# First keys shared by two engines, first values in another bank, last channel sums behind the first projections, and two loads swapped

## The chip, the cores and the metric

The kernel runs on one core of one Trainium2 chip. The metric is the device time of one execution in microseconds (us). Before the change three executions took 256.57, 258.16 and 258.94 us; their median is 258.16 us. All data is float32.

## The reference

The input x is 16 images of 64 channels, 16 x 16 pixels. Four blocks follow one another, and each adds its result to its own input: `x = x + block(_gn(x))`, with `_gn` a GroupNorm of 32 groups (two channels each). Cut to what matters:

```
def _gn(v, G=32):                     # mean and variance over 2 channels x 256 pixels
    ((g - m) / jnp.sqrt(s + eps))
x = x + _L0_conv_ref(_gn(x), ...)     # two gated 1x1 convolutions, a projection, then:
    x = x * sigmoid(mlp(avg) + mlp(mx))                          # a gate per channel
    s = concatenate([x.mean(1), x.max(1)]);  x * sigmoid(_conv(s, sa_w, 3))   # a gate per pixel, 7x7
x = x + _L1_conv_ref(_gn(x), ...)     # keys, queries, values as 1x1 projections; three channel
                                      # attentions over a pyramid of two blurs
x = x + _L2_conv_ref(_gn(x), ...)     # a 3x3 convolution, half of its taps masked
x = x + _L3_conv_ref(_gn(x), ...)     # attention: 8 heads of 8 channels, areas of 64 pixels,
                                      # plus a 5x5 depthwise convolution of the values, projection
```

In the last block the keys are `k = scale * (W x) + shift`, and each score is a product of q and k over the 8 channels of one head.

## The kernel before

The 16 images lie in 8 tiles of 128 partitions (two images of 64 channels) by 256 pixels. Two tiles are a pair (j = 0 to 3), and two pairs are a group (g = 0, 1). One Python list, `SCHEDULE`, sets the order of steps; each engine walks through the same list and does its own part of each step, strictly in that order. Group 1 mostly runs some steps behind group 0, so that one group's products cover the other's vector work. Semaphores join the engines: `then_inc` on a producing instruction, `wait_ge` ahead of a consuming one. The places that matter here are these.

**End of the first block.** `tokens4(jj, g)` on TensorE transposes a pair (128 x 128 blocks, line 510), and `map_sums(jj, g)` on VectorE (line 1068) takes from PSUM the sum and the maximum over the channels, four reductions for a pair. `mean4(g)` (line 1078) turns the sums into means and raises `sT_ready`. TensorE's `conv7(g)` (line 525) waits for it, ScalarE's `spatial_gate(g)` takes its tanh (line 1431), TensorE's `add0` (`spread_map`, line 453) spreads the gate over the channels, and VectorE's `add0` applies it (lines 1086 and 1088). Before the change VectorE does `map_sums(1, 1)` and `mean4(1)` at the end of its step `norm(1, 0)`.

The part of the order that this touches is, for all engines, `("norm", 1, 0), ("in1", 0, 0), ("conv7", 1), ("in1", 1, 0), ("add", 0, 1), ("add", 1, 1), ("pyramid", 0), ("norm", 1, 1)`.

**First projections of the second block.** `in1(jj, g)` on TensorE transposes a pair of normalised tiles (line 545), projects the keys (line 548), and then queries and values (line 555). VectorE's `in1` is `keys_max` (line 1101, which waits for the keys' product, and lines 1103 and 1104), `tokens` (1122), `level_max` (1115, 1116) and `queries_sub` (1132). ScalarE's is a copy of the transposes (1444), `exp_keys` (1439, which waits for line 1104), `exp_level` (1459), the copy of the values (1497) and `exp_queries` (1473, which waits for a subtraction on GpSimd, line 1655). `pyramid(g)` (line 567) follows on TensorE when both pairs of a group are through.

**PSUM.** There are eight banks. `claim` hands them out in rings, and makes TensorE wait until the last reader of the bank is done. In the last block the rings are S = [0, 3, 4, 7] for scores, T = [1], M = [5], pos = [6], o = [2] and v0 = [7]. When the last block starts, the last users of banks 1 and 2 are the two halves of the third block's pair 3, which ScalarE's `het_out(1, 1)` (line 1415) reads.

**Start of the last block.** `start3` on TensorE is `keys_values3(0)` (lines 729 and 731) and `queries3(0)` (718). VectorE's `first_keys` (line 1231) reads the keys from PSUM four times, each time with a scale and a shift that are zero outside one head of each quadrant, and so writes four masked copies `km`. ScalarE writes the padded values (1533) and the queries (1523). `scores3(0)` (line 770) waits for all four copies. For later pairs ScalarE does it in two steps: `block3_k` writes `k3`, and `masked_keys` (line 1554) makes each copy. `block3_v(0)` transposes the values (line 742) into bank 5, from which `values_in` (1548) takes them. `keys_values3(1)` claims bank 5 after it. In the steady loop, `probs_T` (line 780) transposes the exponentials that `exp3` (1561) wrote and `probs_out` (1567) copies the result; `softmax_max` and `softmax_in` on VectorE are lines 1261 and 1268.

**Loads.** SyncE issues x's first pair, then `param` (43.5 KB), then the head of `const` (64 KB) with the matrix `pairavg`, then weights. The first use of `pairavg` is the GroupNorm's product on TensorE (line 381).

Of the kernel before, what the change touches and what calls it, by code (L numbers as in the profile page):

```python
# [134 lines left out]
def program(nc, x_in, const_in, weight_in, param_in, out):  # L135
# [11 lines left out]
    with ExitStack() as ctx:  # L147
# [39 lines left out]
        def sm(cols):  # L187
            small_bytes[0] += cols
            assert small_bytes[0] <= 1200
            return small[:, small_bytes[0] - cols:small_bytes[0]]  # L190
# [16 lines left out]
        lmax, lbias = ([sm(NP) for _ in range(3)] for _ in range(2))  # L207
        lsum, lrec = (sm(3 * NP).rearrange("p (t s) -> p t s", t=NP) for _ in range(2))
        pe_w, pe4_w = sm(25), sm(10)
        km_s, km_t = sm(HG), sm(HG)  # L210
        amax, abias, asum, arec = (sm(3 * NP).rearrange("p (t s) -> p t s", t=NP) for _ in range(4))
        qmax, qsum, qrec = (sm(NP * NK * 2) for _ in range(3))
        smax = sb("smax", NT * HEADS).rearrange("p (t h) -> p t h", t=NT)
# [71 lines left out]
        def values_of(t):  # L285
# [24 lines left out]
                 " qmax_ready qsub_ready qexp_ready qrec_ready qsm_ready vb_mm q_mm q_ready "  # L310
                 "lT_mm lT_ready l_mm  a_mm ctxT_ready "
                 "amax_ready arec_ready att_ready cw_mm mix_ready y1out_mm  "
                 "het_mm q3_mm q3_ready kv3_mm k3_ready km_ready kms_ready v3_ready flat_ready va_mm va_ready pe_mm acc_ready acc_step low_product low_ready "
                 "s_mm smax_ready ssub_ready e3_ready e3T_mm e3T_ready o_mm orec_ready ob_ready oT_mm opp_ready "
                 "y3out_mm xt_ready yout_ready dve_small").split()
        S = {n: sem(n) for n in names}
# [4 lines left out]
         qmax_ready, qsub_ready, qexp_ready, qrec_ready, qsm_ready, vb_mm, q_mm, q_ready,  # L321
         lT_mm, lT_ready, l_mm, a_mm, ctxT_ready,
         amax_ready, arec_ready, att_ready, cw_mm, mix_ready, y1out_mm,
         het_mm, q3_mm, q3_ready, kv3_mm, k3_ready, km_ready, kms_ready, v3_ready, flat_ready, va_mm, va_ready, pe_mm, acc_ready, acc_step, low_product, low_ready,
         s_mm, smax_ready, ssub_ready, e3_ready, e3T_mm, e3T_ready, o_mm, orec_ready, ob_ready, oT_mm, opp_ready,
         y3out_mm, xt_ready, yout_ready, dve_small) = (S[n] for n in names)

# [19 lines left out]
        def claim(pe, key, sem_of_reader, value, kind="bulk"):  # L347

            n = ring[kind][claimed[kind] % len(ring[kind])]
            claimed[kind] += 1  # L350
            if n in reader:
                pe.wait_ge(*reader[n])
            reader[n] = (sem_of_reader, value)
            where[key] = n
            return n
# [5 lines left out]
        def _(pe):  # L361
# [359 lines left out]
            def keys_values3(j, kind):  # L721

                pe.wait_ge(xn_ready[j // 2], 3 * NG + 2 * (j % 2) + 2)
                at_k = claim(pe, ("k3", j), *((k3_ready, j) if j else (km_ready, HG)), "M")
                at_v = claim(pe, ("v3", j), v3_ready, j + 1, kind)
                src = xn3[:, 2 * j:2 * j + 2, :].rearrange("p t n -> p (t n)")
                for b in range(2):
                    own, other = (slice(C * s, C * s + C) for s in (b, 1 - b))
                    mm(bank(at_v)[other, :], wt("vW")[own, own], src[own, :], start=True, stop=True,
                       tile_position=(C * b, C * (1 - b)))  # L730
                    last = mm(bank(at_k)[own, :], wt("kW")[own, own], src[own, :], start=True, stop=True,
                              tile_position=(C * b, C * b))
                last.then_inc(kv3_mm, 1)
# [95 lines left out]

            scores3(0)  # L830
            het(1, 1, 6, 9)
            block3_v(0, "M")
            pe.wait_ge(diag_ready, 3)
            for w in range(NT):
                t, r = divmod(w, 4)
# [36 lines left out]
        def _(dve):  # L872
# [65 lines left out]
            def norm(l, g):  # L938
                if l == 0:
                    for t in range(NG * g, NG * (g + 1)):  # L940
                        gn_stats(0, t, x_loaded[t // 2], 16)
                    gn_aggr(0, g)
                    if g == 0:
                        dve.wait_ge(param_loaded, 16)
                        v.tensor_scalar(bn_ve, par("v"), 1e-5, None, ALU.add).then_inc(bn_ve_ready, 1)
                    gn_variance(0, g)
                    gn_coefs(0, g)
                    c = slice(NG * g, NG * (g + 1))
                    v.tensor_tensor(xmean[:, c], gn_d[0][:, c], gn_rs[0][:, c], ALU.mult).then_inc(xmean_ready, 1)
                    for t in range(NG * g, NG * (g + 1)):  # L950
                        gn_apply(0, t, xn0[:, t, W:W + HW])
                elif l == 1 and g == 0:

                    gn_variance(1, 0)
                    map_sums(0, 1)
                    gn_coefs(1, 0)
                    for t in range(NG):
                        gn_apply(1, t, xn1[:, t, :])
                    map_sums(1, 1)
                    mean4(1)  # L960
                elif l == 1:
                    later_norm(1, g, lambda t: xn1[:, t, :])
                elif l == 2:
                    gn_variance(2, g)
                else:

                    dve.wait_ge(y1out_mm, NP)
                    later_norm(3, g, lambda t: xn3[:, t, :])
# [53 lines left out]
            def later_weights():  # L1022

                dve.wait_ge(w_late, 16)
                dve.wait_ge(const_loaded, 16)
                v.tensor_tensor(w0br, par("w0"), par("br"), ALU.mult).then_inc(bias_ready, 1)
                for at, of in ((km_s, bn_s), (km_t, bn_t)):
                    v.tensor_scalar(at, cst("headmask"), of[:, BNK:BNK + 1], None, ALU.mult).then_inc(kms_ready, 1)
                v.tensor_reduce(hb_sum, par("hb"), X_AXIS, ALU.add).then_inc(bias_ready, 1)
                v.tensor_tensor(wr_s, wt("Wr"), wt("w0_row"), ALU.mult).then_inc(row_ready, 1)  # L1030

# [37 lines left out]
                    last.then_inc(sT_part, 1)  # L1069

            def conv7(g):
                if g == 0:
                    mean4(0)

            def mean4(g):
                dve.wait_ge(sT_part, 4 * (g + 1))
# [148 lines left out]

            def first_keys():

                dve.wait_ge(kms_ready, 2)
                dve.wait_ge(kv3_mm, 1)
                for h in range(HG):  # L1230
                    v.tensor_scalar(km[:, 0, :, h, :], bank(where[("k3", 0)]).rearrange("p (t m) -> p t m", t=8),
                                    km_s[:, h:h + 1], km_t[:, h:h + 1], ALU.mult, ALU.add).then_inc(km_ready, 1)

            def positions(j):

# [111 lines left out]
        def _(act):  # L1347
# [200 lines left out]
                    a.activation(dst[:, :, :, hh, 0:8], src[:, :, :, hh, :], ACT.Copy).then_inc(va_ready, 1)  # L1548

            def masked_keys(j, h):  # L1550
                act.wait_ge(k3_ready, j)
                if j >= 2:
                    act.wait_ge(s_mm, 8 * (j - 1))
                a.activation(km[:, j % 2, :, h, :], k3[:, j % 2, :, :],
                             ACT.Copy, scale=cst("headmask")[:, h:h + 1]).then_inc(km_ready, 1)
# [13 lines left out]
            def start3():  # L1569
                block3_v(0)  # L1570
                block3_q(0)

            steps = {"gate": gates, "taps": taps_out, "conv": input_gate, "y1": silu1, "y2": silu2, "y3": silu3,
                     "mlp2": channel_gate, "h4T": second_scaled, "conv7": spatial_gate, "in1": in1, "pyramid": pyramid_out,
# [138 lines left out]
        @block.sync  # L1713
        def _(sp):
            def load_x(j):
                sp.dma_start(X[:, 2 * j:2 * j + 2, :], x_dram[:, 2 * j:2 * j + 2, :]).then_inc(x_loaded[j], 16)

            load_x(0)
            sp.dma_start(param, param_in).then_inc(param_loaded, 16)
            head = const_at["pairavg"][1]  # L1720
            sp.dma_start(const[:, 0:head], const_in[:, 0:head]).then_inc(pairavg_loaded, 16)
            cut = weight_at["K7"][0]
            sp.dma_start(weight[:, 0:cut], weight_in[:, 0:cut]).then_inc(w_early, 16)
            load_x(2)
            load_x(3)
            sp.dma_start(const[:, head:const_n], const_in[:, head:const_n]).then_inc(const_loaded, 16)
            sp.dma_start(weight[:, cut:weight_n], weight_in[:, cut:weight_n]).then_inc(w_late, 16)

            def shifted_values(j):
                sp.wait_ge(v3_ready, j + 1)  # L1730
                if j >= 2:
                    sp.wait_ge(pe_mm, j - 1)
                for c in range(4):
                    for s in range(PE_ROWS):
                        rows = v_pad[32 * c:32 * c + 32, 2 * j:2 * j + 2, :, :].rearrange("p t y x -> p (t y x)")
                        sp.dma_start(v4[32 * s:32 * s + 32, j % 2, c, 0:V4_COLS], rows[:, 20 * s:20 * s + V4_COLS]).then_inc(v4_ready[j % 2], 16)

            sp.wait_ge(x_ready[1], NP)
            shifted_values(0)
            shifted_values(1)  # L1740
            shifted_values(2)
            for t in range(NP):
                if t % 2 == 0 and t // 2 + 3 < CH:
                    shifted_values(t // 2 + 3)
                sp.wait_ge(yout_ready, t + 1)
                for q in range(2):
                    sp.dma_start(out_dram[t // 2, t % 2, q], yout[C * q:C * q + C, t % 4, :]).then_inc(stored[t % 4], 16)
            for r in range(4):
                sp.wait_ge(stored[r], 32 * NP // 4)
# [158 lines left out]
```

## Time and profile before

| | |
|---|---|
| three executions | 256.57, 258.16, 258.94 us |
| the profiled execution | 255.24 us, its span 253.1 us |
| mean granted TensorE clock | 0.971 of full speed |
| busy share of the span (averages over stages with different limits) | TensorE 86%, VectorE 69%, ScalarE 56%, GpSimd 35% |
| DMA | 11.84 MB, mean 47 GB/s |

The span runs from the first to the last instruction; the execution's own time has about 2.1 us around it. In the rows, PE is TensorE's matmul, PEld its weight load, DVE is VectorE, ACT is ScalarE, POOL is GpSimd and SP is SyncE. L12 is line 12 of the kernel.

### The profile page before, as it was taken

To read this page: it belongs to the slowest core of one execution; us is meant where nothing else is said; L and a number is where in the kernel's file an instruction comes from. 1 tells how busy PE (TensorE), PEld (TensorE's weight loads), DVE (VectorE), ACT (ScalarE), POOL (GpSimd) and SP (SyncE) were. 2 spreads that over 40 slices of the span, in tenths; PEclk is the share of its full clock that TensorE was granted. 3 is DMA by queue.
4 is the path that set the end of the run, shared out by engine and by line. 5 is a ranking of instruction groups with operands and counts; after the bars stand their busy time and mean duration, and the time that the engine had idled before them with its cause. 6 is when DMAs were issued, how large, how long until landed. Compare 5 with 4: busy or idle time off the path is not lost. (4 is left out here: it accounts for less than half of the span.)

```text
span 253.1 us, 6515 instructions
## 1 busy us (share of the span) xinstructions
PE 216.8 (86%) x2522; PEld 143.5 (57%) x2522; DVE 173.8 (69%) x483; ACT 142.5 (56%) x352; POOL 87.5 (35%) x94
## 2 busy tenths in 40 slices
PE   7889798768499888998969899569979999999992
PEld 7646575536485575497757564344544564555471
DVE  3664524265889398077989628749599499969953
ACT  8324268844077469789840113588678668644530
POOL 7440000000111113111001104459989918999000
PEclk9997889979999999999997999999999999999999
DMA  6930000000000000000000001566115303530002
GB/s 171 408 129 3 1 3 1 3 0 0 3 0 0 4 0 0 0 4 3 3 0 4 3 3 25 123 146 149 30 31 122 87 3 90 139 73 3 23 22 62
DMA packets 6190, 11.84 MB, mean 47 GB/s; under 512 B 1552, under 2 KB 3728, under 8 KB 5904
## 3 DMA queue, kind: packets, MB, share of 16 engines
q1 hardware_dynamic: 5888, 11.17, 16.4%
q8 instruction: 20, 0.33, 0.6%
q10 hardware_dynamic: 272, 0.26, 0.3%
q14 instruction: 10, 0.08, 0.1%
HBM read 4.48 MB, written 1.05 MB: 22 GB/s over the span
## 5 line engine op out<-in xcount | busy, mean ns | idle before, releaser
L1626 POOL TENSOR_TENSOR small<-small 128x4 f32<-128x4 f32 x8 | 8.2, 1023 | 101.1 <-DVE small L910 101.1
L1694 POOL TENSOR_SCALAR region<-v_pad,small 128x512 f32<-128x512 f32 x20 | 31.9, 1602 | 0.0
L1561 ACT ACTIVATE region<-region 128x512 f32<-128x512 f32 x32 | 20.1, 629 | 12.1 <-DVE region L1268 12.1
L1261 DVE TENSOR_REDUCE smax<-psum 128x8 f32<-128x512 f32 x32 | 21.8, 681 | 7.0 <-PE psum L770 7.0
L1567 ACT ACTIVATE region<-psum 128x512 f32<-128x512 f32 x32 | 19.0, 593 | 13.5 <-PE psum L780 13.3
L780 PEld LDWEIGHTS psum<-const,region 128*128 128x128 f32 x128 | 13.5, 140 | 18.9 <-issue 13.9
L1268 DVE TENSOR_TENSOR region<-psum,smax 128x512 f32<-128x512 f32 x32 | 22.1, 690 | 1.0
L780 PE MATMUL psum<-const,region 128*128 128x128 f32 x128 | 20.7, 284 | 1.8 <-ACT region L1561 1.0
L1699 POOL TENSOR_TENSOR region<-region 128x512 f32<-128x512 f32 x16 | 20.4, 1278 | 1.3
L798 PE MATMUL psum<-region 128*64 128x18 f32 x512 | 20.7, 213 | 0.2 <-DVE region L1280 0.2
L798 PEld LDWEIGHTS psum<-region 128*64 128x64 f32 x512 | 17.6, 137 | 5.8 <-issue 5.8
L752 PE MATMUL psum<-region,w 128*32 128x512 f32 x136 | 18.7, 618 | 0.0
L1415 ACT ACTIVATE X<-psum,small 128x256 f32<-128x256 f32 x8 | 3.4, 471 | 24.9 <-PE psum L704 24.9
L704 PE MATMUL psum<-xn_pad,weight 64*64 64x256 f32 x288 | 17.2, 378 | 0.0
L891 DVE BATCH_NORM_STATS2 small<-X 128x6 f32<-128x256 f32 x32 | 12.3, 420 | 6.3 <-DMA X<-x 3.0
L367 PE MATMUL psum<-zeros 128*128 128x128 f32 x72 | 14.9, 367 | 1.0 <-DVE zeros L930 1.0
L1444 ACT ACTIVATE region<-psum 128x512 f32<-128x512 f32 x20 | 11.0, 626 | 7.1 <-PE psum L545 7.1
L367 PEld LDWEIGHTS psum<-zeros 128*128 128x128 f32 x72 | 12.8, 266 | 3.0 <-issue 1.8
L1255 DVE SCALAR_TENSOR_TENSOR xn_pad<-v_pad,small,xn_pad 128x256 f32<-128x256 f32 x24 | 14.3, 635 | 0.0
L567 PE MATMUL psum<-region,const 128*128 128x512 f32 x32 | 14.2, 597 | 0.0
L704 PEld LDWEIGHTS psum<-xn_pad,weight 64*64 64x64 f32 x288 | 10.7, 132 | 5.1 <-issue 1.1
L770 PE MATMUL psum<-region 32*64 32x256 f32 x256 | 9.0, 386 | 4.5 <-DVE region L1268 3.7
(181 smaller groups left out, 471.0 us busy)
## 6 DMA issues: line engine op xcount, KB each, us to landing
region<-v_pad SPq DMA_DIRECT2D x64, 90.0 KB, 2.2
weight<-weight_in SPq DMA_DIRECT2D x1, 1504.0 KB, 11.7
const<-const_in SPq DMA_DIRECT2D x1, 1042.0 KB, 8.6
out<-xn_pad SPq DMA_DIRECT2D x16, 64.0 KB, 2.0
X<-x SPq DMA_DIRECT2D x3, 256.0 KB, 6.3
weight<-weight_in SPq DMA_DIRECT2D x1, 694.0 KB, 6.1
X<-x ACTq DMA_DIRECT2D x1, 256.0 KB, 3.6
const<-const_in SPq DMA_DIRECT2D x1, 64.0 KB, 4.0
```

Of the source, the lines that this page charges most:

```text
L367: mm(bank(n, 256, 384), zeros, zeros, start=True, stop=True)
L704: last = mm(bank(where[("het", j, b)], 0, HW)[C * p:C * p + C, :], hetW[rows, tap, :], xn_pad[rows, 2 * j + p, dy:dy + W, dx:dx + W], star ...
L752: last = mm(bank(n)[32 * c:32 * c + 32, :], w4[:, c % 2, dx, :], v4[:, j % 2, c, :].rearrange("p (t y x) -> p t y x", t=2, y=20)[:, :, 0:W ...
L780: last = tr(bank(n, q * 128, (q + 1) * 128), e3[:, w % NE, q * 128:(q + 1) * 128], ident)
L798: last = mm(dst[half, a2, 1 - b, h:h + 2, :].rearrange("p h e -> p (h e)"), e3T[:, w % NE, at + 64 * c:at + 64 * c + 64], values_of(t)[:, ...
L1255: v.scalar_tensor_tensor(out=a, in0=v_pad[:, t, dy:dy + W, 4:4 + W], scalar=pe_w[:, 5 * dy + 4:5 * dy + 5], in1=a, op0=ALU.mult, op1=ALU.a ...
L1261: v.tensor_reduce(smax[:, w, :], src, X_AXIS, ALU.max).then_inc(smax_ready, 1)
L1268: v.tensor_tensor(s_sub[:, w % NE, :].rearrange("p (h m) -> p h m", h=HEADS), src, smax[:, w, :].unsqueeze(2).broadcast_to([P, HEADS, AP_] ...
L1561: a.activation(e3[:, u % NE, :], s_sub[:, u % NE, :], ACT.Exp, scale=HD ** -0.5).then_inc(e3_ready, 1)
L1567: a.activation(e3T[:, u % NE, :], bank(where[("e3T", u)]), ACT.Copy).then_inc(e3T_ready, 1)
L1694: g_.tensor_scalar(total if i == 0 else part, win, w_i, None, ALU.mult).then_inc(low_product, 1)
L1699: g_.tensor_tensor(total, total, part, ALU.add).then_inc(low_ready, 1)
```

## The change

VectorE's `first_keys` reads the keys from PSUM once and writes `k3`, waits for that, and makes two of the four masked copies from SBUF; ScalarE makes the other two at the end of `start3`. The small tensors `km_s` and `km_t`, the two instructions that filled them and their semaphore go. The first values are transposed into bank 2 (ring o) instead of bank 5 (ring M). VectorE does `map_sums(1, 1)` and `mean4(1)` in its step `conv7(1)`, behind `in1(0, 0)`, instead of in `norm(1, 0)`. SyncE issues the head of `const` ahead of `param`.

```diff
-        km_s, km_t = sm(HG), sm(HG)
...
             def keys_values3(j, kind):
-                at_k = claim(pe, ("k3", j), *((k3_ready, j) if j else (km_ready, HG)), "M")
+                at_k = claim(pe, ("k3", j), k3_ready, j + 1, "M")
...
             scores3(0)
             het(1, 1, 6, 9)
-            block3_v(0, "M")
+            block3_v(0, "o")
...
                     for t in range(NG):
                         gn_apply(1, t, xn1[:, t, :])
-                    map_sums(1, 1)
-                    mean4(1)
...
-                for at, of in ((km_s, bn_s), (km_t, bn_t)):
-                    v.tensor_scalar(at, cst("headmask"), of[:, BNK:BNK + 1], None, ALU.mult).then_inc(kms_ready, 1)
...
             def conv7(g):
-                if g == 0:
-                    mean4(0)
+                if g == 1:
+                    map_sums(1, 1)
+                mean4(g)
...
             def first_keys():
-                dve.wait_ge(kms_ready, 2)
                 dve.wait_ge(kv3_mm, 1)
-                for h in range(HG):
-                    v.tensor_scalar(km[:, 0, :, h, :], bank(where[("k3", 0)]).rearrange("p (t m) -> p t m", t=8),
-                                    km_s[:, h:h + 1], km_t[:, h:h + 1], ALU.mult, ALU.add).then_inc(km_ready, 1)
+                v.tensor_scalar(k3[:, 0, :, :].rearrange("p t m -> p (t m)"), bank(where[("k3", 0)]),
+                                bn_s[:, BNK:BNK + 1], bn_t[:, BNK:BNK + 1], ALU.mult, ALU.add).then_inc(k3_ready, 1)
+                dve.wait_ge(k3_ready, 1)
+                for h in range(2):
+                    v.tensor_scalar(km[:, 0, :, h, :], k3[:, 0, :, :], cst("headmask")[:, h:h + 1], None, ALU.mult)\
+                        .then_inc(km_ready, 1)
...
             def masked_keys(j, h):
-                act.wait_ge(k3_ready, j)
+                act.wait_ge(k3_ready, j + 1)
...
             def start3():
                 block3_v(0)
                 block3_q(0)
+                masked_keys(0, 2)
+                masked_keys(0, 3)
...
             load_x(0)
-            sp.dma_start(param, param_in).then_inc(param_loaded, 16)
             head = const_at["pairavg"][1]
             sp.dma_start(const[:, 0:head], const_in[:, 0:head]).then_inc(pairavg_loaded, 16)
+            sp.dma_start(param, param_in).then_inc(param_loaded, 16)
```

## Rows read from the trace of the kernel before

**Rows 1.** Timeline, 68 to 74 us: start, duration, engine, line, tiles, count, idle before.
```profile
68.06 1.38 DVE L926 TENSOR_SCALAR region<-X,small 128x256 f32<-128x256 f32 x4
...
69.34 1.02 PE L548 MATMUL psum<-region,weight 128*128 128x512 f32 x2
69.36 1.41 DVE L1068 TENSOR_REDUCE sT<-psum 128x4 f32<-128x256 f32 x4
...
70.80 0.23 DVE L1078 TENSOR_SCALAR sT<-sT 128x128 f32<-128x128 f32 x1
70.94 0.68 DVE L1101 TENSOR_REDUCE small<-psum 128x2 f32<-128x512 f32 x1
...
72.08 1.08 PE L525 MATMUL psum<-weight,sT 128*32 128x128 f32 x32
...
73.45 0.68 DVE L1132 TENSOR_REDUCE small<-region 128x8 f32<-128x512 f32 x1
```

**Rows 2.** Timeline, 74 to 86 us, up to the pyramid and the next mean.
```profile
74.64 0.69 DVE L1101 TENSOR_REDUCE small<-psum 128x2 f32<-128x512 f32 x1 [0.51 <-PE psum L548]
...
75.64 0.23 DVE L1104 TENSOR_SCALAR small<-small,param 128x2 f32<-128x2 f32 x1
...
76.46 0.48 ACT L1439 ACTIVATE region<-psum,small 128x256 f32<-128x256 f32 x1
...
78.28 7.13 PE L567 MATMUL psum<-region,const 128*128 128x512 f32 x16
...
85.57 0.16 DVE L908 TENSOR_TENSOR small<-small,psum 128x4 f32<-128x4 f32 x1 [2.88 <-PE psum L381]
```

**Rows 3.** Busy time in single microseconds, then granted clock, DMA share, GB/s.
```profile
56.00:57.00 1.00, 1.00 (x5) 0.35 (x2) 0.28 (x1) 0.80 (x3) 0.00 (x0) 0.50 0.00 0
...
64.00:65.00 1.00, 0.00 (x0) 0.00 (x0) 0.97 (x3) 0.00 (x0) 0.00 (x0) 1.00 0.00 0
```

**Rows 4.** TensorE's timeline, 48 to 69 us: one product at either clock.
```profile
50.84 1.08 PE L482 MATMUL psum<-region,weight 128*64 128x256 f32 x8
53.87 0.95 PE L510 MATMUL psum<-const,region 128*128 128x128 f32 x4 [1.94 <-DVE region L1058]
54.75 1.98 PE L482 MATMUL psum<-region,weight 128*64 128x256 f32 x8
```

**Rows 5.** DMA issues (KB each, us to landing).
```profile
const<-const_in SPq DMA_DIRECT2D x1, 64.0 KB, 4.0
param<-param_in SPq DMA_DIRECT2D x1, 43.5 KB, 3.3
```

**Rows 6.** Timeline around 5 us.
```profile
5.29 0.36 DVE L899 BATCH_NORM_AGGREGATE small<-small 128x2 f32<-128x6 f32 x4
...
5.84 0.56 PE L381 MATMUL psum<-small,const 128*128 128x8 f32 x2 [0.59 <-DMA const<-const_in]
```

**Rows 7.** Timelines of single engines, 155 to 177 us.
```profile
158.29 1.12 PE L770 MATMUL psum<-region 32*64 32x256 f32 x32 [0.70 <-issue]
...
160.80 0.66 PE L742 MATMUL psum<-const,region 128*128 128x128 f32 x4
...
164.65 0.61 PE L729 MATMUL psum<-region,weight 64*64 64x512 f32 x1 [1.57 <-issue]
...
155.22 2.97 DVE L1231 TENSOR_SCALAR region<-psum,small 128x512 f32<-128x512 f32 x4
...
176.70 1.00 DVE L926 TENSOR_SCALAR region<-X,small 128x256 f32<-128x256 f32 x1
...
156.17 0.78 ACT L1523 ACTIVATE region<-psum,small 128x512 f32<-128x512 f32 x1 [0.23 <-PE psum L718]
160.99 0.84 ACT L1415 ACTIVATE X<-psum,small 128x256 f32<-128x256 f32 x2 [4.05 <-PE psum L704]
...
164.58 0.60 ACT L1567 ACTIVATE region<-psum 128x512 f32<-128x512 f32 x1
...
168.94 1.32 ACT L1554 ACTIVATE region<-region,const 128x512 f32<-128x512 f32 x2
```

More of the change, by code:

```diff
@@ L312, in program @@
                  "amax_ready arec_ready att_ready cw_mm mix_ready y1out_mm  "
-                 "het_mm q3_mm q3_ready kv3_mm k3_ready km_ready kms_ready v3_ready flat_ready va_mm va_ready pe_mm acc_ready acc_step low_product low_ready "
+                 "het_mm q3_mm q3_ready kv3_mm k3_ready km_ready  v3_ready flat_ready va_mm va_ready pe_mm acc_ready acc_step low_product low_ready "
                  "s_mm smax_ready ssub_ready e3_ready e3T_mm e3T_ready o_mm orec_ready ob_ready oT_mm opp_ready "
@@ L323, in program @@
          amax_ready, arec_ready, att_ready, cw_mm, mix_ready, y1out_mm,
-         het_mm, q3_mm, q3_ready, kv3_mm, k3_ready, km_ready, kms_ready, v3_ready, flat_ready, va_mm, va_ready, pe_mm, acc_ready, acc_step, low_product, low_ready,
+         het_mm, q3_mm, q3_ready, kv3_mm, k3_ready, km_ready, v3_ready, flat_ready, va_mm, va_ready, pe_mm, acc_ready, acc_step, low_product, low_ready,
          s_mm, smax_ready, ssub_ready, e3_ready, e3T_mm, e3T_ready, o_mm, orec_ready, ob_ready, oT_mm, opp_ready,
```

## The prediction

> **What bounds the kernel now.** I read the page's busy shares first: TensorE 86%, VectorE 69%, ScalarE 56%. No engine is full, so a part is worth what it does to the wait that ends last in its own stretch. The page's chain of waits covers only the last 36 us, where the change touches nothing, so I read timelines around the four places instead. At 68 to 74 us [rows 1] TensorE runs without a gap: keys' product, query and value products, and at 72.08 the 7x7 convolution of group 1 (line 525). Its input was ready at 70.80 + 0.23 = 71.03, so the convolution waited for TensorE and not for VectorE: a slack of 1.05 us. At 74 to 86 us [rows 2] ScalarE's exponentials of the second pair release the last spread of the gate, and the pyramid follows at 78.28 and keeps TensorE for 7.13 us. VectorE then sat idle for 2.88 us until TensorE's next GroupNorm mean. So this stretch goes at TensorE's pace, and a later start of the pyramid is a later everything.
>
> **The change part by part.** The sum is made on the profiled execution, 255.24 us (span 253.1 and 2.1 around it). The median of the three runs is 2.9 us above it, so I carry the difference over to the median.
>
> *Channel sums behind the first projections.* The sums and their mean take VectorE from 69.36 to 71.03: 1.67 us [rows 1]. After the change they stand behind `keys_max`, `tokens`, `level_max` and `queries_sub`, which took from 70.94 to 73.45 + 0.68 = 74.13, 3.19 us [rows 1]. These cannot use all of the freed time: `keys_max` waits for the keys' product, which ends at 69.34 + 1.02 = 70.36 [rows 1], and VectorE is through with the normalised tiles at 68.06 + 1.38 = 69.44. So VectorE idles for 0.9 us, starts at about 70.40, ends `queries_sub` at 73.59 (0.54 earlier), and has the means at 73.55 + 1.67 = 75.2. TensorE walks through its list strictly in order: it is through with `in1(0, 0)` at 72.1, the next step is `conv7(1)`, and everything else stands behind. It waits to 75.26: idle for 3.2 us, against none now.
>
> What follows, at the same durations: the convolution starts 3.18 us later (75.26 for 72.08), and so do the second pair's keys and VectorE's `keys_max` on them (74.64 becomes 77.82). VectorE's last bias (75.64 + 0.23 = 75.87) becomes 79.05. ScalarE took it up only at 76.46, behind its own queue; now it waits and starts at 79.10. That is 2.64 us later; 0.5 us of the shift is taken up there [rows 2]. The exponentials release the last spread of the gate and with it the pyramid, so 78.28 becomes 80.92. VectorE's part of `add0` moves by about 3.2 us, and that eats into the 2.88 us for which it waited at 85.57 while that wait itself moves out by 2.64: still covered. Term: +2.64 us. What is gained, ScalarE's first exponentials 0.5 us earlier, ends in front of TensorE, which waits.
>
> *The clock.* The granted clock falls to half (1.2 of 2.4 GHz) at some places: a slice around 56 us has 0.50 [rows 3], after TensorE had waited 1.94 us [rows 4]. A slice without any product, at 64 us, kept 1.00 [rows 3], so a wait of that size can go either way. None in this stretch is as long as the new one. Eight products of line 482 took 1.08 us at full and 1.98 us at half clock [rows 4], so work doubles nearly. From 75.26 to the end of the second keys there is 2.5 us of TensorE work (72.08 to 74.6, as `keys_max` began at 74.64 [rows 1, 2]). All of it at half clock costs +2.5, none +0; the fall may also come inside the wait and be partly over when work resumes. I take half of it, +1.2, which is near the 0.90 us that the product of line 482 lost, and keep 0 and 2.5 as bounds.
>
> The Trainium skill (TensorE: Matmul & The Clock Gate, "HAM oscillation — how this bites in real kernels") says that a long enough wait of TensorE throttles the clock again, so that the burst behind it starts cold. By it the term is surely above zero; by the slice at 64 us alone it might be zero.
>
> *Head of `const` ahead of `param`.* From issue to landing the load takes 4.0 us, `param` 3.3 us [rows 5]. TensorE had been idle for 0.59 us when the load of `const` released the mean's product at 5.84, and VectorE had its statistics at 5.29 + 0.36 = 5.65 [rows 6]. With the load one issue earlier the product can start at about 5.7: a gain of 0.13 us at most. `param` lands an issue later; VectorE needs it for one small instruction that it does while it waits for the mean's product. Term: -0.1, bounds -0.13 and +0.2.
>
> *First keys.* Now: four reads of PSUM on VectorE, 155.22 to 158.19, and the scores start at 158.29 [rows 7]. After: one read, to 155.96 (2.97 / 4 = 0.74), then two from SBUF. A 128x256 one from SBUF took 1.38 / 4 = 0.345 [rows 1], so at most 0.70 for 512 columns, and VectorE is done by 157.4. ScalarE finishes the queries at 156.17 + 0.78 = 156.95 and then makes two copies of the kind of line 1554, 1.32 us for two: 158.27 [rows 7]. The scores wait for both engines, so they start 0.08 us later than now, or up to 0.1 earlier where instructions overlap. Term: 0. VectorE's freed 0.8 us lies in front of its wait for the scores. The two removed instructions at 25.7 us stood ahead of an idle VectorE: 0.
>
> *First values in bank 2.* The transposes started at 160.80; now they wait for ScalarE to read the third block's last half from bank 2, to 160.99 + 0.84 = 161.83: up to 1.0 us later. In return `keys_values3(1)` no longer waits for `values_in` to leave bank 5, a wait of 1.57 us on TensorE [rows 7]. But behind it stands `probs_T(1)`, whose bank is read by ScalarE's copy at 164.58 + 0.60 = 165.18 [rows 7], and that copy stands behind `values_in`, which now starts some tenths later. What is left is about 0.1. Bounds: -1.57 (the whole wait gone) and +1.0. Term: -0.05.
>
> **Sum:** 2.64 + 1.2 - 0.1 + 0 - 0.05 = +3.7 us: 258.9 for the profiled execution, and 261.9 on the median. As the typical run is slower than the profiled one and may already hold a half-clock stretch near this place, I take 0.3 off: 261.6.
>
> **Rivals.**
> *The clock holds.* The wait comes but stays at full clock, as the slice at 64 us did: +2.64 - 0.15 = +2.5, 260.7. Against it: the wait is longer than the one of 1.94 us after which the clock fell.
>
> *The ports.* VectorE's keys from SBUF run beside GpSimd's copy and taps. A VectorE instruction of the kind that took 0.345 us took 1.00 at 176.70, beside GpSimd work [rows 1, 7]. At +0.65 on each of two keys VectorE ends at 158.7 instead of 158.19: +0.5 on the forecast, 262.1. The Trainium skill (SBUF — State Buffer, "Who interferes with whom") has a rule for it: of a VectorE instruction in a two-port mode and a GpSimd one, the second to issue blocks until the first is done. By it the keys' delay is a whole GpSimd instruction.
>
> *The freed bank pays.* This one ends on the other side: not slower. If ScalarE delivers `values_in` early enough, the 1.57 us of idle TensorE in front of `keys_values3(1)` go entirely, the second GroupNorm mean and the second scores come that much earlier, and with 0.7 from the wait in front of the first scores (idle 0.70) it gives -2.3. It needs the channel sums to cost little too: where the clock holds, 2.5 - 2.3 = +0.2, 258.4. It decides where `probs_T(1)` starts before 164.2. Against it: ScalarE's queue there is full, and bank 2 comes free later than bank 5 did.
>
> *The sums do not move.* If the convolution's start were set by something else than VectorE, the first part would cost nothing: -0.15 in all, 258.0. The order of the steps speaks against it.
>
> **How the numbers follow.** Forecast 0.57; clock holds 0.22; ports 0.06; freed bank 0.10; sums cost nothing 0.05. The range takes in the forecast with its clock bounds (260.4 less a little to 263.2) and the holding clock with the runs' own spread below; it leaves out the last two cases: 258.9 to 263.4. About 1% (2.6 us) is what a measurement of this kernel can tell from no change. Slower by more: nearly all of the forecast and of the ports, and a third of the holding clock, 0.66. Within 1%: the rest of those and most of the last two, 0.29. Faster by over 1%: 0.05.
>
> **What would show it.** Right: in the new trace line 1068's last four reductions stand behind line 1132; TensorE is idle for about 3.2 us in front of the second group of line 525, released by line 1078; the pyramid's first product comes 2.6 to 4.3 us later; a stretch of clock 0.5 lies at 74 to 79 us; the scores of the last block start within 0.1 us of where they did after their GroupNorm; line 729's second group has lost its idle time, and line 381's second product in it has not come earlier. Wrong: TensorE without a gap there, or a shift in front of the pyramid that is gone by its end.

## The result, and the profile after

The change made the kernel slower. Over 20 executions of each kernel the median went from 257.18 to 259.66 us; the ratio is 1.0126, with a 95% interval of 1.0078 to 1.0174, so about 3.2 us; the medians are 2.5 us apart (ratio 1.0096), the means over all 20, 256.80 and 259.56 us, 2.8 us. The prediction's figure was 261.6 (+3.4 on the median that it started from), its range 258.9 to 263.4. The comparison leaves out executions more than 1.5% above the fastest of the same kernel, and since TensorE's clock spreads each kernel over 6 us or more, I give medians of all executions beside the ratios below.

The profiled execution took 259.81 us, with a span of 258.0 us. Cut at three places that both traces have, the spans compare like this:

| stretch | before | after | difference |
|---|---|---|---|
| start to the first transposes of the second block | 68.85 | 66.83 | -2.02 |
| from there to the pyramid | 9.43 | 14.53 | +5.10 |
| from there to the last block's first scores | 80.01 | 79.91 | -0.10 |
| from there to the end | 94.81 | 96.73 | +1.92 |

The second line is where the channel sums moved. The timeline of the changed kernel there (start, duration, engine, line, tiles, count, idle before and what ended it; line 544 is the transposes, 547 the keys' product, 1097 `keys_max`, 1128 `queries_sub`, 1063 the sums, 1074 their mean, 524 the 7x7 convolution, 1437 `exp_keys`, 566 the pyramid, 907 the first step behind the next GroupNorm mean):

```profile
66.83 0.66 PE L544 MATMUL psum<-const,region 128*128 128x128 f32 x4 [1.38 <-DVE region L925]
...
67.33 1.02 PE L547 MATMUL psum<-region,weight 128*128 128x512 f32 x2
...
68.39 0.69 DVE L1097 TENSOR_REDUCE small<-psum 128x2 f32<-128x512 f32 x1 [0.96 <-PE psum L547]
...
70.90 0.68 DVE L1128 TENSOR_REDUCE small<-region 128x8 f32<-128x512 f32 x1
...
71.50 1.41 DVE L1063 TENSOR_REDUCE sT<-psum 128x4 f32<-128x256 f32 x4
...
72.94 0.23 DVE L1074 TENSOR_SCALAR sT<-sT 128x128 f32<-128x128 f32 x1
...
73.27 1.94 PE L524 MATMUL psum<-weight,sT 128*32 128x128 f32 x32 [3.14 <-issue]
...
79.25 0.47 ACT L1437 ACTIVATE region<-psum,small 128x256 f32<-128x256 f32 x1 [2.36 <-DVE small L1100]
...
81.36 7.13 PE L566 MATMUL psum<-region,const 128*128 128x512 f32 x16
...
88.65 0.16 DVE L907 TENSOR_TENSOR small<-small,psum 128x4 f32<-128x4 f32 x1 [2.25 <-PE psum L380]
```

Against [rows 1] VectorE idles 0.96 us for the keys' product, the sums stand behind line 1128, and TensorE, which had no gap here, is idle for 3.14 us in front of the convolution. The profile writes "issue" for that gap and names no releaser; VectorE's line 1074, for which the convolution waits, ended 0.1 us before it started. The convolution then takes 1.94 us instead of 1.08, and ScalarE's exponentials, which had stood behind ScalarE's own queue [rows 2], wait 2.36 us for VectorE. The busy times of that stretch (engines' busy time, then the granted clock, DMA share and GB/s) show why the rest is slow too:

```profile
71.00:72.00 1.00, 0.00 (x0) 0.00 (x0) 1.00 (x3) 0.97 (x4) 0.34 (x1) 1.00 0.00 0
72.00:73.00 1.00, 0.00 (x0) 0.00 (x0) 0.97 (x4) 0.86 (x4) 0.71 (x1) 0.62 0.00 0
73.00:74.00 1.00, 0.73 (x16) 0.76 (x20) 0.17 (x1) 0.37 (x1) 0.00 (x0) 0.50 0.00 0
...
78.00:79.00 1.00, 1.00 (x6) 1.00 (x6) 0.93 (x3) 0.00 (x0) 0.00 (x0) 0.50 0.00 0
```

The clock fell inside the wait and stayed at half, 1.2 GHz, until 79. (In each row stand the stretch, its length, the busy times of TensorE, its weight loads, VectorE, ScalarE and GpSimd, then the three others.) The last block of the changed kernel, one engine after the other (line 1225 writes the keys, 1229 and 1552 make the masked copies, 769 is the scores, 741 the first values' transposes, 779 the probabilities' transposes):

```profile
161.27 1.12 PE L769 MATMUL psum<-region 32*64 32x256 f32 x32 [0.68 <-issue]
...
164.97 0.63 PE L741 MATMUL psum<-const,region 128*128 128x128 f32 x4 [1.11 <-ACT X L1413]
...
168.71 0.63 PE L779 MATMUL psum<-const,region 128*128 128x128 f32 x4 [1.62 <-ACT region L1565]
...
171.51 2.01 PE L769 MATMUL psum<-region 32*64 32x256 f32 x32 [2.06 <-DVE region L1266]
...
158.18 0.78 DVE L1225 TENSOR_SCALAR region<-psum,small 128x512 f32<-128x512 f32 x1
159.00 1.27 DVE L1229 TENSOR_SCALAR region<-region,const 128x512 f32<-128x512 f32 x2
...
159.85 1.32 ACT L1552 ACTIVATE region<-region,const 128x512 f32<-128x512 f32 x2
```

From the first keys' instruction to the scores it takes 161.27 - 158.18 = 3.09 us; before, 158.29 - 155.22 = 3.07 [rows 7]. From the first scores to the second it is 10.24 us against 10.22. The wait of 1.57 us in front of the second keys [rows 7] has gone, and 1.62 us stand in front of the next transposes in its place.

### The profile page after: what moved, and what is told of

Its sections match the earlier page's. It is cut to its first block and busy times, and to the rows that moved or that the text cites. A ratio compares the mean times of both kernels' runs of the same rounds, so it can differ in the third digit from the quotient of the medians.

```text
span 258.0 us, 6513 instructions
## 1 busy us (share of the span) xinstructions
PE 215.9 (84%) x2522; PEld 142.5 (55%) x2522; DVE 173.0 (67%) x480; ACT 143.8 (56%) x354; POOL 88.4 (34%) x94
## 2 busy tenths in 40 slices
DMA packets 6190, 11.84 MB, mean 46 GB/s; under 512 B 1552, under 2 KB 3728, under 8 KB 5904
## 3 DMA queue, kind: packets, MB, share of 16 engines
HBM read 4.48 MB, written 1.05 MB: 21 GB/s over the span
## 5 line engine op out<-in xcount | busy, mean ns | idle before, releaser
L1253 DVE SCALAR_TENSOR_TENSOR xn_pad<-v_pad,small,xn_pad 128x256 f32<-128x256 f32 x24 | 15.0, 663 | 0.0
L366 PE MATMUL psum<-zeros 128*128 128x128 f32 x72 | 12.8, 327 | 1.0 <-DVE zeros L929 1.0
L769 PE MATMUL psum<-region 32*64 32x256 f32 x256 | 9.9, 418 | 3.5 <-DVE region L1266 2.8
L366 PEld LDWEIGHTS psum<-zeros 128*128 128x128 f32 x72 | 10.9, 230 | 2.6 <-issue 1.5
```

The lines of the kernel that those rows point to most:

```text
L366: mm(bank(n, 256, 384), zeros, zeros, start=True, stop=True)
L1253: v.scalar_tensor_tensor(out=a, in0=v_pad[:, t, dy:dy + W, 4:4 + W], scalar=pe_w[:, 5 * dy + 4:5 * dy + 5], in1=a, op0=ALU.mult, op1=ALU.a ...
```

## The experiments

My theory was that the loss is the delay of 2.64 us that comes of the wait in front of the convolution, plus what the clock adds, and that the other parts come to nothing. The main rival put the loss into the last block, where the changed kernel shows a stretch at half clock.

**The sums back in their old place, all else changed.**

```diff
+                    map_sums(1, 1)
+                    mean4(1)
...
-                if g == 1:
-                    map_sums(1, 1)
-                mean4(g)
+                if g == 0:
+                    mean4(0)
```

> The changed kernel with one part undone: VectorE does map_sums(1, 1) and mean4(1) in norm(1, 0) again; the shared first keys, the other bank and the swapped loads stay. Theory (the sums behind the projections make TensorE wait in front of conv7(1), all else is near zero): TensorE's gap of 3.1 us there is gone, norm mean of group 0 to pyramid start is 12.5 to 12.8 us again instead of 17.6, and the time is that of the kernel before within 0.3%, so ratio 0.997 to 1.003. Rival (the cost sits in the last block, where a half-clock stretch lies at 171 to 175 us in the changed kernel): ratio stays near 1.012 and the gap's removal is taken up later.

Measured: ratio 0.999 (0.9946 to 1.0034), median 255.78 us of 12 executions against 256.55.

```profile
68.87 0.66 PE L544 MATMUL psum<-const,region 128*128 128x128 f32 x4 [1.38 <-DVE region L925]
...
72.10 1.08 PE L524 MATMUL psum<-weight,sT 128*32 128x128 f32 x32
...
78.29 7.13 PE L566 MATMUL psum<-region,const 128*128 128x512 f32 x16
```

From the first transposes to the pyramid it is 9.42 us, and the convolution has no gap in front of it. The loss was in this part; the other parts together lie within the interval, 0.5% faster to 0.3% slower. The expectation counts the same stretch from the product of the GroupNorm's mean, some 3.2 us earlier: 78.29 - 65.66 = 12.63 us here and 81.36 - 63.62 = 17.74 in the changed kernel.

**The sums moved, and nothing else.**

> The kernel before with only the sums moved behind the first projections. Theory: the whole loss, ratio 1.010 to 1.018, and TensorE idle for 3.1 us in front of conv7(1). Rival (the loss is shared with the last block's parts): ratio 1.000 to 1.006.

Measured: ratio 1.0013 (0.9919 to 1.0106), which is in the rival's range and not in the theory's; but one execution took only 253.38 us, and the ratio rests on three of the twelve. The median of all 12 is 259.91 us against 256.55, 1.3% more, and the mean 259.20 against 256.59, 2.6 us more. So the times alone do not decide here, and the trace has to. TensorE's timeline:

```profile
66.62 0.66 PE L545 MATMUL psum<-const,region 128*128 128x128 f32 x4 [1.38 <-DVE region L926]
...
73.05 1.08 PE L525 MATMUL psum<-weight,sT 128*32 128x128 f32 x32 [3.13 <-issue]
...
78.69 7.13 PE L567 MATMUL psum<-region,const 128*128 128x512 f32 x16
```

The same wait of 3.13 us, but the convolution takes 1.08 us: here the clock held. From the first transposes to the pyramid it is 12.07 us, 2.64 more than the 9.43 before. That is the term of the prediction to the hundredth. The changed kernel's 14.53 us is 2.46 more again: that is the clock's part in that execution.

**The gap filled.** In the changed kernel, with zeros multiplied ahead of the wait:

```diff
-                if g == 0:
-                    keep_clock(n, 2)
+                keep_clock(n, (2, 11)[g])
```

> The changed kernel with eleven products of zeros (about 2.9 us of TensorE work, on columns nobody reads) in the gap in front of conv7(1); they end before the sums are there. Theory: the wait itself stays (2.64 us up to the pyramid) and the clock no longer falls there, so from the first L544 product to the pyramid 12.1 us instead of 14.5 (before: 9.4), and the ratio to before is about 1.009 to 1.011, some 0.4 to 0.9% under the changed kernel's profile. Rival (the clock costs nothing on the median, as other executions keep it anyway): the ratio stays at 1.012 to 1.014. Rival (the clock falls all the same, as zeros don't count as activity): half clock at 73 to 79 us as in the changed kernel.

```profile
69.52 2.62 PE L366 MATMUL psum<-zeros 128*128 128x128 f32 x22
72.77 1.08 PE L523 MATMUL psum<-weight,sT 128*32 128x128 f32 x32 [0.63 <-DVE sT L1073]
...
78.40 7.13 PE L565 MATMUL psum<-region,const 128*128 128x512 f32 x16
```

TensorE is busy for 2.62 of the 3.1 us, the releaser now reads VectorE's mean, the clock held, and the stretch is 12.02 us. Ratio 1.0101 (1.0035 to 1.0166), median 258.68 of 6. So the wait delays the pyramid whether TensorE idles or multiplies zeros. The 0.25% below the changed kernel's ratio lies within both intervals: the clock's mean share isn't shown by time. Nor is it shown that the zeros held the clock, since it held without them in the run above.

**The sums midway.** Only `keys_max(0)` ahead of them:

```diff
-                if g == 1:
-                    map_sums(1, 1)
-                mean4(g)
+                if g == 0:
+                    mean4(g)
...
                 keys_max(j)
+                if j == 0:
+                    map_sums(1, 1)
+                    mean4(1)
                 tokens(j)
```

> The changed kernel with the sums and their mean placed behind keys_max(0) alone, ahead of tokens, level_max and queries_sub. VectorE then has the means about 1.9 us earlier than in the changed kernel. Theory: TensorE waits 1.2 to 1.4 us in front of conv7(1) instead of 3.1, the clock mostly holds, from the first L544 product to the pyramid 10.0 to 10.3 us (before 9.4, changed 14.5), ratio 1.001 to 1.005. Rival (any move behind the projections costs the same, because ScalarE's queue and not the length of the wait decides): ratio 1.010 or more.

```profile
67.52 0.66 PE L544 MATMUL psum<-const,region 128*128 128x128 f32 x4 [1.38 <-DVE region L925]
...
71.98 1.08 PE L524 MATMUL psum<-weight,sT 128*32 128x128 f32 x32 [1.15 <-issue]
...
78.00 7.13 PE L566 MATMUL psum<-region,const 128*128 128x512 f32 x16
```

A wait of 1.15 us and 10.48 us to the pyramid: +1.05. So the loss grows with what stands ahead of the sums, 0, 1.05 and 2.64 us for waits of 0, 1.15 and 3.13. It is a bit over the 10.3 that I expected, the wait a bit under 1.2. The times do not fit: the ratio is 0.9886 (0.9800 to 0.9972), which neither theory nor rival forecast. It rests on two of six executions, of 253.08 and 253.40 us; the median of the six is 257.60, and one took 393 us. I take the stretch from this run and nothing from its times.

**The bank.** All four profiles with the first values in bank 2 had a half-clock stretch around 170 us, and the two without had none, so I suspected the bank edit. First both parts undone, then the bank edit alone:

```diff
-            block3_v(0, "M")
+            block3_v(0, "o")
```

> The changed kernel with two parts undone: the channel sums are in norm(1, 0) again and the first values are transposed into bank 5 again. Left are the shared first keys and the swapped loads. All four kernels with the values in bank 2 showed a half-clock stretch at about 167 to 177 us, the two with bank 5 did not. Theory A (the bank edit moves TensorE's work away from the waits of 1.6 and 2.1 us around the second mean and so brings the clock fall there): here no half-clock stretch at 165 to 178 us, the second scores' product takes 1.1 us, and the time is 1 to 1.5 us under that of e1_sums_back, so ratio to before 0.990 to 0.996. Theory B (the falls there are chance): the ratio is that of e1_sums_back, 0.997 to 1.000, and the stretch may or may not lie there.

> The kernel before with only the first values moved to bank 2. Theory A: idle of 1.57 us in front of the second keys goes and 1.6 us come in front of the second transposes; second scores within 0.1 us of where they were after the first scores, but a half-clock stretch at 166 to 177 us; ratio 1.002 to 1.008. Theory B: ratio 0.998 to 1.002, no clock fall there more often than in the kernel before.

The first gave six executions from 250.67 to 487 us, ratio 0.9868 (0.9733 to 1.0003): inconclusive, as it takes in both forecasts. Its profile is as theory A has it, full clock from 139 to 250 us and the second scores in 1.12 us. The second: ratio 1.0004 (0.9944 to 1.0065), median 257.15 of 12 against 256.91. Yet its profile has the stretch at half clock, 166 to 177 us, and TensorE's gaps are those of the changed kernel:

```profile
161.47 0.63 PE L742 MATMUL psum<-const,region 128*128 128x128 f32 x4 [1.11 <-ACT X L1415]
165.20 0.63 PE L780 MATMUL psum<-const,region 128*128 128x128 f32 x4 [1.61 <-ACT region L1567]
...
168.02 2.02 PE L770 MATMUL psum<-region 32*64 32x256 f32 x32 [2.06 <-DVE region L1268]
```

**Other gaps filled.** The four half-clock stretches in the first 136 us of the kernel before each follow a wait, of 1.26, 1.50, 1.94 and 1.14 us. On top of the kernel with both parts undone:

```diff
-                    keep_clock(n, (9, 4, 2, 0)[l])
+                    keep_clock(n, (9, 4, 5, 0)[l])
...
+                if (i, g) == (0, 1):
+                    keep_clock(GATE_BANKS[0], 4)
...
-                if i == 0 and g == 0:
-                    keep_clock(n, 1)
+                if (i, g) in ((0, 0), (1, 0)):
+                    keep_clock(n, (1, 5)[i])
...
-                if j == 0:
-                    keep_clock(n, 3)
+                if j < 2:
+                    keep_clock(n, (3, 6)[j])
...
+                if t == 4:
+                    keep_clock(n, 4)
```

> As e5_no_sums_no_bank, with more products of zeros in four gaps of TensorE in the first 135 us (4 in front of the second gates, 5 in front of the second tap sums, 6 in front of the second transposed pair, 3 more in front of the third block's mean and 4 in front of out_product(4)). Theory (each gap of 1.1 to 1.9 us can cost a half-clock stretch of some 3 us): three or four of the four half-clock stretches of the kernel before (20, 31, 55, 133 us) are gone, 1.0 to 1.6 us each, ratio 0.975 to 0.988. Rival (the zeros delay the real work as much as the clock gives back): ratio 0.993 to 1.003.

Ratio 0.9902 (0.9835 to 0.9970), median 255.32 of 12 against 256.91: it lies between the theory's 0.975 to 0.988 and the rival's 0.993 to 1.003. In its profile (execution 252.35 us, span 249.9) the clock is full up to 245 us; at the four places:

```profile
20.00:21.00 1.00, 1.00 (x11) 0.96 (x11) 0.38 (x2) 0.19 (x1) 0.00 (x0) 1.00 0.00 0
30.00:31.00 1.00, 1.00 (x6) 0.89 (x5) 0.00 (x0) 0.32 (x1) 0.00 (x0) 1.00 0.00 0
54.00:55.00 1.00, 0.28 (x12) 0.28 (x16) 0.74 (x3) 0.00 (x0) 0.00 (x0) 1.00 0.00 0
133.00:134.00 1.00, 0.90 (x13) 0.79 (x15) 0.96 (x4) 0.00 (x0) 0.00 (x0) 1.00 0.00 0
```

What the zeros themselves gave in time is not shown: the same kernel without them, the run with both parts undone, had 0.9868 on two executions and its lowest at 250.67 us, against 250.92 here.

**Three keys on VectorE, one on ScalarE**, on top of that:

```diff
-                for h in range(2):
+                for h in range(3):
...
-                masked_keys(0, 2)
                 masked_keys(0, 3)
```

> As e7_filled_gaps, with three of the four first masked keys on VectorE and one on ScalarE. Theory (ScalarE's two copies end last in the changed kernel, at 161.17, 0.9 us behind VectorE's two of 0.64 us each): VectorE's third ends 0.64 us later and the scores start 0.2 to 0.3 us earlier; ratio 0.001 under e7_filled_gaps, not to be told apart by time, but in the trace from the first keys' instruction to the scores 2.8 us instead of 3.1. Rival (the third copy waits for GpSimd's tap): VectorE ends last, 3.3 us or more.

```profile
152.38 0.78 DVE L1230 TENSOR_SCALAR region<-psum,small 128x512 f32<-128x512 f32 x1
153.20 2.10 DVE L1234 TENSOR_SCALAR region<-region,const 128x512 f32<-128x512 f32 x3
...
155.40 1.12 PE L773 MATMUL psum<-region 32*64 32x256 f32 x32 [0.61 <-issue]
```

The third copy adds 0.83 us (2.10 less 1.27), so VectorE now ends last, at 155.30, and the keys take 3.02 us instead of 3.09. Neither figure of the expectation was met. Ratio 0.9855 (0.9765 to 0.9944), median 252.34 of 6; the intervals of this run and the last overlap, so no gain from the third key is shown by time.

**The two main parts once more, on the filled kernel.**

> e8_three_keys once more, as the kernel that the next two are compared with on the same chip. Its filled gaps hold the clock in the first 135 us, so it should scatter less. Ratio to before 0.980 to 0.990, median 252 to 255 us.

> e9_filled_again with the first values in bank 2, as the change has it. Theory A (the bank edit brings a clock fall around the second mean; in the profiles so far the last block, from its first scores to the end, lasted 96.7 to 98.7 us in all five kernels with bank 2 and 94.8 to 95.4 us in all five without): a half-clock stretch at 160 to 175 us, first scores to end 97 us or more, and a median 1 to 3 us over e9_filled_again. Theory B (in timed executions both fall there as often; e6_bank_alone was at 1.000 of before): medians equal within 0.7 us.

> e9_filled_again with the channel sums behind the first projections, as the change has it. Theory: 2.64 us more from the first L544-type product to the pyramid if the clock holds and about 5 if it falls in the wait; median 2.6 to 4.5 us over e9_filled_again. Rival (the wait costs mostly where the clock falls for other reasons): under 1.5 us.

> The kernel before, unchanged, for a second profile of it. Theory A: no half-clock stretch between 160 and 180 us, first scores to end 94.8 to 95.5 us. Theory B: such a stretch can appear here too, with 97 us or more. In front of conv7(1) no wait of TensorE, and 9.4 us from the first product of line 545 to the pyramid, whatever the clock did before.

The filled kernel again: ratio 0.9856 (0.9748 to 0.9964), median 256.15 of 6, against 252.34 of 6 in the run before: its twelve executions range from 251.34 to 257.96 us. By both ratios, on four and on two of six executions, it is faster than the kernel before, though the second median is only 0.5 us under that kernel's 256.62 of the same series. That the zeros make it scatter less did not come true. With bank 2: 255.29 of 12, the lowest 252.85, ratio 1.0006 (0.9953 to 1.0059). Its profile is that of theory A, half clock from 163 to 174 us and 98.95 us from the first scores, but its median is 0.9 us under that of the filled kernel and not 1 to 3 us over it. With the sums behind the projections: 258.23 of 12, ratio 1.0089 (1.0016 to 1.0161). That is 2.1 us over the filled kernel's median and 3.8 over its mean (258.72 against 254.89); the theory said 2.6 to 4.5 for the median, the rival under 1.5, and six executions of the filled kernel do not decide between them. In the trace it is plain: from the first transposes to the pyramid 80.55 - 68.48 = 12.07 us, the clock held, and TensorE waited 3.14 us:

```profile
68.48 0.66 PE L546 MATMUL psum<-const,region 128*128 128x128 f32 x4 [1.38 <-DVE region L929]
...
74.92 1.08 PE L526 MATMUL psum<-weight,sT 128*32 128x128 f32 x32 [3.14 <-issue]
...
80.55 7.13 PE L568 MATMUL psum<-region,const 128*128 128x512 f32 x16
```

The filled kernel itself, with bank 5, had in its second profile the half-clock stretch in the last block:

```profile
160.00:161.00 1.00, 0.19 (x4) 0.22 (x8) 0.54 (x1) 0.95 (x3) 0.00 (x0) 0.50 0.72 170
166.00:167.00 1.00, 0.88 (x16) 0.67 (x24) 0.05 (x1) 0.99 (x2) 1.00 (x1) 0.50 0.64 147
```

So had the kernel before in its second profile, at 167 to 175 us, with 98.36 us from the first scores to the end; in front of `conv7(1)` it has no wait, and 9.42 us to the pyramid. Theory A, that the bank edit is what brings the fall, is gone in this form. What the profiles say is weaker: six of six with bank 2 have it, two of eight with bank 5. With it the last block lasts 96.7 to 99.7 us from its first scores, without it 94.8 to 95.4. The time of the bank edit alone, 1.0004, does not bear a cost of 2 us out. Whether it makes the fall more frequent stays open.

## Why the prediction was right, and where not

**The wait.** Right: VectorE idle for 0.96 us (forecast 0.9), TensorE idle for 3.13 us (forecast 3.2), the stretch up to the pyramid 2.64 us longer where the clock held. In the changed kernel's own profile the pyramid came 5.10 us later, counted from the first transposes, and so outside the 2.6 to 4.3 us that the prediction names as a sign; the clock is the rest. Taken up nowhere after it: 79.91 us from the pyramid to the scores against 80.01. VectorE's wait for the next mean shrank from 2.88 to 2.25 us, as forecast: still covered. Undoing this part alone brings the time back; doing it alone gives the same wait and the same 2.64 us in the trace.

**The clock.** The mechanism was right and the term mis-sized: +1.2 was a middle that no profile shows. The profiles show 0 (two of three with the wait unfilled) or 2.46 (one), near the upper bound of 2.5, since the clock fell about 1.0 us before the work resumed (0.62 in the slice at 72 us) and stayed down behind the keys' product. The step that failed is the halving: where the sums had moved, 0 and 2.5 were two cases and not a range around 1.2. The old order isn't free of it either: with both parts undone the clock fell ahead of the same stretch, at 67 us, and the stretch took 11.42 us instead of 9.42:

```profile
67.00:68.00 1.00, 0.42 (x4) 0.22 (x2) 0.97 (x4) 0.00 (x0) 0.68 (x1) 0.64 0.00 0
68.00:69.00 1.00, 0.21 (x1) 0.21 (x2) 1.00 (x4) 0.00 (x0) 0.00 (x0) 0.50 0.00 0
```

So part of what the wait costs on the clock is paid anyway in some executions. The times fit a mean term well under 2.46: the means over all executions differ by 2.76 us for the whole change and by 2.61 for the sums alone, about what the wait costs by itself. The scatter of the executions makes these differences good to between 1 and 2 us (an estimate from their lists), so a small term is not excluded. The Trainium skill's rule that a long enough wait starts the next burst cold (TensorE: Matmul & The Clock Gate, "HAM oscillation — how this bites in real kernels") agrees with the changed kernel's trace, 0.50 at 73 us behind 3.14 us idle. Two profiles kept 1.00 behind 3.13 and 3.14 us, so a wait of this length is not long enough every time. The prediction said that by the rule the term is surely above zero; the measurement decides, and it is not sure. That the whole came out near the forecast (3.2 us by the ratio and 2.5 by the medians measured, 3.7 less 0.3 forecast) is in part luck. Another part is the starting point: the three executions that the prediction started from had a median 1.0 us above that of the twenty.

**The loads.** A term of -0.1 was right in size, its cause less steady than forecast. In the changed kernel VectorE releases the mean's product at 5.75 [rows 6: 5.84], but the kernel before did the same in its second profile, where the load landed in 3.4 us and not 4.0:

```profile
5.71 0.39 PE L381 MATMUL psum<-small,const 128*128 128x8 f32 x2 [1.00 <-DVE small L899]
```

And with the sums back in place, the load of the weights ended the wait of the next product, at 8.87 us, so that even a gain does not always pass, and the mean's product itself started at 5.98, later than before the change:

```profile
8.87 0.36 PE L395 MATMUL psum<-small,weight 128*128 128x4 f32 x2 [1.73 <-DMA weight<-weight_in]
```

In all ten profiles with the swapped order the load of `const` took 3.2 to 3.5 us and VectorE released the mean's product, at 5.62 to 5.98 us; in the four with the old order the load took 3.4 to 4.2 us and was the releaser in two, at 5.71 to 6.04. The prediction did not price what is late next there. The 2.02 us that the profile after is ahead at 68 us are not this part: the kernel before reached that point at 66.79 in its second profile, in which the clock had fallen, up to there, at the same three places as in the profile after (7 to 15, 27 to 32 and 51 to 56 us) and not where it fell in the first (19 to 24, 30 to 34 and 54 to 58).

**First keys.** Right: 3.09 against 3.07 us, ScalarE's copies last at 161.17. VectorE's two took 1.27 us, under the bound of 1.40; the rival of the ports was wrong in time, since VectorE was done 0.9 us ahead of ScalarE. But VectorE's first copy took 0.49 us and its second 0.86, and GpSimd's copy beside them took 0.89 us instead of 0.63. That fits the two getting in each other's way; no run here takes GpSimd's work away to show it.

```profile
159.41 0.86 DVE L1229 TENSOR_SCALAR region<-region,const 128x512 f32<-128x512 f32 x1
159.09 0.89 POOL L1682 COPY region<-v_pad 128x512 f32<-128x512 f32 x1 [3.32 <-ACT v_pad L1531]
```

**First values.** Right as far as the path goes: +0.02 us from scores to scores (forecast -0.05), with the transposes later by 1.2 us, a little over the forecast's bound of 1.0 (3.70 us behind the first scores, before 160.80 - 158.29 = 2.51) and the wait in front of the second keys gone to the next transposes, which stand behind ScalarE's copy. The freed bank paid nothing. The last block as a whole took 1.92 us more in this profile, with a half-clock stretch from 171 to 175 us. What the moved gap does to the clock the prediction did not ask.

**The chances.** "Slower by over 1%" had 0.66. It came by the ratio, 1.0126, and by a little: the interval reaches down to 1.0078, and the medians are 0.96% apart.

## What to carry to other kernels

Before moving work behind something "to let the other start sooner", find who waits for the moved work and what stands behind that waiter in its own queue: here VectorE gained 0.5 us at a place with slack, and TensorE, strictly in order, stood for 3.1 us with everything else queued behind one convolution. Price a freed resource by the next thing that is late, not by the wait that it removes. And where a tensor clock can fall, treat its cost as one of two values rather than as a mean. Filling known gaps with spare products is worth a trial: with the shared keys and the swapped loads kept, the filled kernel had a ratio of 0.990, and 0.986 with the third key moved. How much of that the zeros gave is not shown, as the same kernel without them had too few executions to compare.

## What the runs showed that I had not expected

In the kernel before, half-clock stretches of 3 us and more followed waits of 1.1 to 1.9 us. With four of those waits filled, three of five profiles had none up to 150 us; the three-key kernel's first profile had one at 92 to 96 us, and the one with the sums moved had three up to 64 us. One stretch in the last block was as long as 14 us (160 to 174): the clock fell inside a wait of 1.6 us, and a second wait, of 2.1 us, lay inside the stretch. The same program shows the stretches in one profile and not in another, and the kernel before scatters from 252.3 to 259.5 us, more than the whole effect of the change: single profiles a few microseconds apart say nothing about a change, while the length of one stretch between two events, at one clock, says it to the hundredth: 9.42 or 9.43 us in all eight profiles with the old order and a full clock, 12.07 in both with the whole wait and a full clock.
